# Sources gathered from the input and layer-normed as gathered rows; statistics of the second node table from the base pass and masked corrections

**Profiler page.** One profiled execution on the slowest core, in us unless ns is written; L12 is line 12 of the kernel. 1 busy time (PEld: TensorE's weight loads), 2 busy tenths in 40 slices (PEclk: granted clock), 3 DMA queues, 4 the chain that ended last, 5 costly groups with the idle time before them and its releaser, 6 DMA issues. The chain is left out here.

```text
span 2600.8 us, 25789 instructions
## 1 busy us (share of the span) xinstructions
PE 1688.0 (65%) x6768; PEld 909.8 (35%) x6768; DVE 1411.5 (54%) x1931; ACT 840.9 (32%) x1330; POOL 1758.7 (68%) x1663
## 2 busy tenths in 40 slices
PE   2405669976419997359997079891666756664665
PEld 1305543322103333323332034340333435553455
DVE  8934334422246664355664545562677766662676
ACT  3402246643200000038886000000455533441343
POOL 7677777777756777577777747776777737777000
PEclk8657879988759998679999589995788876675888
DMA  5557963322425442533334266552565544521757
GB/s 209 198 100 298 332 222 86 90 75 55 78 66 167 151 153 84 168 100 96 96 96 125 62 181 200 176 163 91 177 219 193 170 120 145 178 92 43 312 213 266
DMA packets 204650, 393.20 MB, mean 151 GB/s; under 512 B 55568, under 2 KB 114968, under 8 KB 204400
## 3 DMA queue, kind: packets, MB, share of 16 engines
q1 hardware_dynamic: 126110, 268.18, 30.3%
q0 software_dynamic: 53104, 59.19, 10.0%
q10 hardware_dynamic: 25314, 64.43, 7.2%
HBM read 258.81 MB, written 138.60 MB: 153 GB/s over the span
## 5 line engine op out<-in xcount | busy, mean ns | idle before, releaser
L936 POOL DMA_INDIRECT edge_channels<-table_x,gidx x400 | 399.4, 999 | 141.6 <-issue 140.0
L1518 POOL DMA_INDIRECT table_mean<-en_out,sidx x200 | 228.0, 1140 | 95.4 <-issue 59.7
L1766 POOL DMA_INDIRECT en_changes<-table_dy,gidx x200 | 225.2, 1126 | 74.8 <-issue 61.2
L989 POOL DMA_INDIRECT gs_rows<-table_x,gidx x200 | 203.5, 1018 | 79.3 <-issue 57.0
L1518 POOL DMA_INDIRECT table_dy<-gv_out,sidx x200 | 196.5, 983 | 87.7 <-issue 61.8
L1518 POOL DMA_INDIRECT table_x<-gv_out,sidx x200 | 196.5, 983 | 85.0 <-issue 56.0
L956 POOL DMA_INDIRECT gx_rows<-table_xt,gidx x200 | 210.5, 1052 | 61.0 <-issue 61.0
L1088 PE MATMUL bank<-edge_channels,wself 128*128 128x512 f32 x400 | 211.9, 655 | 23.1 <-DVE gl_self L1204 17.2
L1394 PE MATMUL bank<-gv_weighted,wout 128*64 128x512 f32 x400 | 205.8, 639 | 27.6 <-DVE gv_weighted L1435 27.4
L1096 PE MATMUL bank<-gl_difference,wedge 80*128 80x512 f32 x400 | 198.2, 618 | 0.0
L1204 DVE SCALAR_TENSOR_TENSOR gl_self<-bank,gl_self 128x512 f32<-128x512 f32 x200 | 134.3, 690 | 115.5 <-PE bank L1096 113.6
(11 more groups left out here) (257 smaller groups left out, 3712.6 us busy)
## 6 DMA issues: line engine op xcount, KB each, us to landing
gv_alpha<-alpha_row SPq DMA_DIRECT2D x400, 128.0 KB
h_sum<-in_x SPq DMA_DIRECT2D x13, 960.0 KB, 4.9
table_x<-h_out ACTq DMA_DIRECT2D x13, 960.0 KB, 3.7
gb_sums<-in_x SPq DMA_DIRECT2D x13, 960.0 KB, 7.8
gb_rows<-table_x ACTq DMA_DIRECT2D x13, 960.0 KB
table_xt<-gb_sums SPq DMA_DIRECT2D x13, 960.0 KB
table_x<-gb_next ACTq DMA_DIRECT2D x13, 960.0 KB, 12.2
ts_rows<-table_x ACTq DMA_DIRECT2D x13, 960.0 KB, 5.2
```

Source lines behind the costliest of these rows:

```text
L936: pool.indirect_dma_start(m["HT"][:, at:at + C], None, m["T"][0][:, :], bass.IndirectOffsetOnAxis(ap=m["gidx"][:, t, side:side + 1], axis= ...
L989: pool.indirect_dma_start(m["G"][i % AHEAD][:, j, :], None, m["T"][1][:, :], bass.IndirectOffsetOnAxis(ap=m["gidx"][:, t, 0:1], axis=0)).t ...
L1518: pool.indirect_dma_start(table[:, :], bass.IndirectOffsetOnAxis(ap=m["sidx"][:, t:t + 1], axis=0), OE[k][:, j, :], None, bounds_check=N - ...
L1766: pool.indirect_dma_start(G[p % RING][:, j, :], None, m["DY"][:, :], bass.IndirectOffsetOnAxis(ap=m["gidx"][:, t, 0:1], axis=0)).then_inc( ...
```

**Timings so far.**

| what | value |
|---|---|
| median time | 2604.42 us |
| profiled execution | 2602.82 us, span 2600.8 us |
| PE busy | 1688.0 us (65%) |
| DVE busy | 1411.5 us (54%) |
| ACT busy | 840.9 us (32%) |
| POOL busy | 1758.7 us (68%) |
| mean DMA rate | 151 GB/s |

**Reference program.**

```python
h = relu(layernorm(x))                       # node rows
for i in range(2):                           # two blocks
    g = relu(graph_norm(h_i))                # mean and variance over all 50,000 rows
    h_{i+1} = gatv2(g, src, dst, edge_attr)  # 4 heads; every node has a self loop too
x = x + h_2 + h                              # block output and residual
h = relu(layernorm(x)); x = x + edge_and_node_mlp(h)
```

**Modification.**

- Sources are gathered from the input x, 4 chunks ahead of the destinations, which still come from the normed table. Every chunk's gathered source rows get their layer norm within `gat_logits` of the first block: three short steps on VectorE (`centre`, `vary`, `scale`) and two on ScalarE (`square`, `root`). The same step forms x + h for the edges' sources, and SyncE stores it; all 200 gathers of x + h are gone, with the wait for them in `gat_softmax`.
- `table_stats` is gone. `gat_base` turns each unit's base upright with one more product and counts it. The rows that are destinations are corrected: in the first `gat_logits` the destinations' base is formed (`found`), masked to one edge for each destination and counted (`mask`); in `gat_values` the final rows are counted likewise (`count`). `norm_coefficients` joins the three.
- In the first `gat_logits` one PSUM bank now serves all turning, and the other holds `found`.

```diff
-GATHERED = 16 * 2 * CT
+GATHERED = 16 * CT
...
+LEAD = 4
...
                 gather_sources(nc, block, held, m, w)
-                table_stats(nc, block, held, m, 1)
-                meet(nc, held, "stats1", block.tensor, block.scalar, block.vector)
                 norm_coefficients(nc, block, held, m, "gn1", m["AB"], a["gn_weight"][1:2, :], a["gn_bias"][1:2, :],
-                                  a["gn_mean_scale"][1:2, :], shift=a["gat_bias"][0:1, :])
+                                  a["gn_mean_scale"][1:2, :], shift=a["gat_bias"][0:1, :], marked=True)
...
-def table_stats(nc, block, held, m, b):
...
+            if marked:
+                act.wait_ge(gone_over, 2)
+                act.dma_start(v[:, 9:13], m["marked_sums"][C:P, :]).then_inc(brought, 16)
...
+            if marked:
+                for n in range(2):
+                    nc.vector.bn_aggr(m["marked_sums"][C:P, 2 * n:2 * n + 2],
+                                      m["marked_stats"][C:P, n, :, :].rearrange("c n s -> c (n s)")).then_inc(gone_over, 1)
...
+            if marked:
+                dve.wait_ge(brought, 16)
+                means, variances, both = v[:, 9:13:2], v[:, 10:13:2], v[:, 13:15]
+                part, before = float(EP) / N, v[:, 15:16]
+                step(nc.vector.tensor_tensor(before, mean, mean, ALU.mult))
+                step(nc.vector.tensor_tensor(var, var, before, ALU.add))
+                step(nc.vector.tensor_tensor(both, means, means, ALU.mult))
+                step(nc.vector.tensor_tensor(both, both, variances, ALU.add))
+                step(nc.vector.tensor_tensor(before, v[:, 14:15], v[:, 13:14], ALU.subtract))
+                step(nc.vector.scalar_tensor_tensor(var, before, part, var, ALU.mult, ALU.add))
+                step(nc.vector.tensor_tensor(before, v[:, 11:12], v[:, 9:10], ALU.subtract))
+                step(nc.vector.scalar_tensor_tensor(mean, before, part, mean, ALU.mult, ALU.add))
+                step(nc.vector.tensor_tensor(before, mean, mean, ALU.mult))
+                step(nc.vector.tensor_tensor(var, var, before, ALU.subtract))
...
+        turn_bank, upright_bank, row_bank = m["bank"][0:2], m["bank"][2:4], m["bank"][4:8]
...
+                pe.wait_ge(counted, USES * i + before(u, 2) + 1 + USES)
+                p, w = (C, TAIL) if tail else (P, W)
+                nc.tensor.matmul(upright_bank[u % 2][0:p, 0:w], m["wmean"][0:p, 0:p], HC[u % 4][0:p, 0:w],
+                                 start=True, stop=True).then_inc(upright, 1)
...
+                    dve.wait_ge(upright, USES * i + u + 1 + USES)
+                    if tail:
+                        nc.vector.bn_stats(m["stats"][0:C, 2 * NSUB, :], upright_bank[u % 2][0:C, 0:TAIL]).then_inc(counted, 1)
+                    else:
+                        nc.vector.bn_stats(m["stats"][:, bass.ds((2 * i + k) * NB + q, 1), :],
+                                           upright_bank[u % 2][:, 0:W]).then_inc(counted, 1)
...
-        pool.wait_ge(m["xt_ready"], 1)
-        more(pool)
...
-def more_gathers(nc, held, m, ctx, stage, first, last):
...
+        def gather(c, side, table, landed):
...
+                at = t * P + side * C
+                pool.indirect_dma_start(m["HT"][:, at:at + C], None, table[:, :],
+                                        bass.IndirectOffsetOnAxis(ap=m["gidx"][:, t, side:side + 1], axis=0)
+                                        ).then_inc(landed[k], 16)
+
+        for c in range(NCH + LEAD):
+            if c < NCH:
+                gather(c, 0, a["x"], rows_landed)
+            if c >= LEAD:
+                gather(c - LEAD, 1, m["T"][0], landed)
...
-        more(pool)
...
+        turn_bank, base_bank = (banks[0:2], None) if back else ((banks[0], banks[0]), banks[1])
...
+                row = m["goes_back_row"] if back else m["last_row"]
+                sp.dma_start(CB[k][C:P, :], row[at].partition_broadcast(C)).then_inc(loaded[k], 16)
...
+            def keep_sums(i):
+                if 0 <= i < NCH:
+                    sp.wait_ge(joined, i + 1)
+                    sp.dma_start(m["XTS"][:, i * CT:(i + 1) * CT, :], XR[i % SUMS][:, :, :]).then_inc(sum_kept[i % SUMS], 16)
...
                     pe.wait_ge(landed[k], GATHERED * (i // 2 + 1))
-                    if i >= 2:
-                        pe.wait_ge(hidden, 2 * (i - 1))
+                    pe.wait_ge(joined, i + 1)
+                    if i:
+                        pe.wait_ge(hidden, 2 * i)
...
+            def found(i):
+                if i:
+                    pe.wait_ge(masked, i)
+                nc.tensor.matmul(base_bank[C:P, :], m["wrow"][C:P, :], chunk(i, slice(C, P)), start=True, stop=True).then_inc(based, 1)
...
             for i in range(NCH):
                 if i + 2 < NCH:
                     turn(i + 2)
                 if i + 1 < NCH:
                     project_self(i + 1)
+                    if not back:
+                        found(i + 1)
                 if i:
                     logits(i - 1)
                 project_edge(i)
...
+            def square(i):
+                if 0 <= i < NCH:
+                    act.wait_ge(rows_landed[i % 2], GATHERED * (i // 2 + 1))
+                    if i >= SUMS:
+                        act.wait_ge(sum_kept[i % SUMS], 16 * (i // SUMS))
+                    nc.scalar.activation(XR[i % SUMS][:, :, :], source_rows(i), ACT.Copy).then_inc(copied, 1)
+                    act.wait_ge(centred, i + 1)
+                    if i >= 2:
+                        act.wait_ge(varied, 2 * (i - 1) - 1)
+                    nc.scalar.activation(SE[i % 2][:, :, :], CE[i % NORM][:, :, :], ACT.Square).then_inc(squared, 1)
+
+            def root(i):
+                if 0 <= i < NCH:
+                    act.wait_ge(varied, 2 * i + 2)
+                    nc.scalar.activation(RE[i % NORM][:, 3, :], RE[i % NORM][:, 2, :], ACT.Sqrt).then_inc(rooted, 1)
...
             for i in range(NCH):
+                if not back:
+                    square(i + 5)
+                    root(i + 4)
                 if i + 2 < NCH:
                     prepare(i + 2)
 ...
+            def centre(i):
+                if 0 <= i < NCH:
+                    x, r = source_rows(i), RE[i % NORM]
+                    dve.wait_ge(rows_landed[i % 2], GATHERED * (i // 2 + 1))
+                    nc.vector.tensor_reduce(r[:, 0, :], x, AX, ALU.add).then_inc(meaned, 1)
+                    dve.wait_ge(meaned, 2 * i + 1)
+                    nc.vector.tensor_scalar(r[:, 1, :], r[:, 0, :], -1.0 / C, None, ALU.mult).then_inc(meaned, 1)
+                    dve.wait_ge(meaned, 2 * i + 2)
+                    if i >= NORM:
+                        dve.wait_ge(scaled, i - NORM + 1)
+                    nc.vector.tensor_tensor(CE[i % NORM][:, :, :], x, r[:, 1, :].unsqueeze(2).to_broadcast([P, CT, C]),
+                                            ALU.add).then_inc(centred, 1)
+
+            def vary(i):
+                if 0 <= i < NCH:
+                    r = RE[i % NORM]
+                    dve.wait_ge(squared, i + 1)
+                    nc.vector.tensor_reduce(r[:, 2, :], SE[i % 2][:, :, :], AX, ALU.add).then_inc(varied, 1)
+                    dve.wait_ge(varied, 2 * i + 1)
+                    nc.vector.tensor_scalar(r[:, 2, :], r[:, 2, :], 1.0 / C, EPS, ALU.mult, ALU.add).then_inc(varied, 1)
+
+            def scale(i):
+                if 0 <= i < NCH:
+                    r, x = RE[i % NORM], XR[i % SUMS][:, :, :]
+                    dve.wait_ge(rooted, i + 1)
+                    nc.vector.reciprocal(r[:, 3, :], r[:, 3, :]).then_inc(inverted, 1)
+                    dve.wait_ge(inverted, i + 1)
+                    dve.wait_ge(copied, i + 1)
+                    nc.vector.scalar_tensor_tensor(source_rows(i), CE[i % NORM][:, :, :], 0.0,
+                                                   r[:, 3, :].unsqueeze(2).to_broadcast([P, CT, C]), ALU.max, ALU.mult).then_inc(scaled, 1)
+                    dve.wait_ge(scaled, i + 1)
+                    nc.vector.tensor_tensor(x, x, source_rows(i), ALU.add).then_inc(joined, 1)
+
+            def norm(slot):
+                centre(slot + 5)
+                vary(slot + 4)
+                scale(slot + 3)
+
+            def mask(i):
+                dve.wait_ge(based, i + 1)
+                dve.wait_ge(loaded[i % RING], LOADED * (i // RING + 1))
+                if i >= 2:
+                    dve.wait_ge(tallied, i - 1)
+                nc.vector.tensor_tensor(MB[i % 2][C:P, :], base_bank[C:P, :], CB[i % RING][C:P, :], ALU.mult).then_inc(masked, 1)
+                dve.wait_ge(masked, i + 1)
+                nc.vector.bn_stats(m["marked_stats"][C:P, 0, i, :], MB[i % 2][C:P, :]).then_inc(tallied, 1)
...
             for i in range(NCH):
+                if not back:
+                    norm(i)
                 if i + 2 < NCH:
                     differ(i + 2)
+                if not back:
+                    mask(i)
                 if back and i + 3 < NCH:
```

(140 more changed lines are left out.)

**After the run.** Slower: a run takes 5.6% more time than it did.

The changed kernel takes 2751.49 us (median of 4 runs, 2747.31 to 2757.7) against 2605.43 us before, measured beside it: 1.0561 times, 95% interval 1.0538 to 1.0585, so 146 us slower. The profiled execution has a span of 2756.0 us, before 2600.8 us.

The account below looks back on a forecast made before the run. A closed VectorE-TensorE loop was to bound the first logits, 9.6 us times 50 being 480 us, ending near 868 instead of 690; 178 - 56 - 40 = 82 us slower gave 2686 us. Predicted 2680 us, range 2610 to 2735.

Parts of the forecast that it names:

- the removals: Statistics between 1060 and about 1135 shrink to coefficients, gaining 56 us; GpSimd-only waits behind both softmaxes vanish, about 18 and 22.
- The loop: First logits: norm, `differ`, mask, `found`, logits, edge products and `set_apart` wait in a ring; 9.4 to 9.6 us a slot.
- TensorE's part of the loop: First logits, each slot: four TensorE steps of about 0.9 us each, 3.6 us in all.
- The rest of the slot: First logits, beside TensorE's steps: VectorE's operations 2.9 us, `differ` held 0.8 longer, `differ` and mask 1.4, one `set_apart` 0.7.
- The base pass: Before the first logits: the extra product and count push its end from 355 to about 372 us.
- The lead-in: Between the base pass's end and the first logits' loop: 16 us.
- the values stage: Values stage: the extra counting hides under the scatters; no added time was put on it.
- The lower end: First logits: better overlap at 7.5 us a slot ends the stage at 763, time about 2580 us; range starts at 2610.
- the sum of 2686 us: Whole kernel: first logits end near 868 instead of 690; 178 - 56 - 40 = 82 us slower, 2686 us.

**Why the forecast was right in direction and too small.**

The forecast was 2680 us, the kernel takes 2751. It had the direction and the mechanism, and the removals nearly; one term of the sum, put at 3.6 us a slot, was 6.6 on average.

**The loop, right.** The forecast said that in each slot of the first logits VectorE's norm, `differ` and mask, TensorE's `found`, logits and edge products, and `set_apart` would follow each other in a closed loop. They do, 11.5 us a slot on average (12.49 in the traced one) where 5.06 us was the stage's own rate before. With `found` put behind the edge products, and all work kept, the slot is 6.7 us and the kernel takes 2506.07 us; with the mask put ahead of the norm instead it takes 2516.86 us. **The main cause of the slowdown is this order: the first logits' span from first to last `set_apart` grew from 316.7 to 566.2 us with it, and is 324.2 us without it.** The gathers no longer set the end of the stage in the change: they were issued by 668 us, some 280 us before it.

**TensorE's part of the loop, the step that failed.** The forecast put `found`, logits and two edge products at 0.9 us each, 3.6 us, from rows whose TensorE was full and had a granted clock of 1.00. In the loop it isn't full: it waits 1.3 to 3.4 us for the mask in most slots, and its clock is 0.64 over 100 us. From the end of the mask to the second `set_apart`, which is what the 3.6 us stood for, the traced slot took 5.43 + 1.71 = 7.1 us and the first 44 slots 6.6 on average. The clock accounts for nearly all of it: in the slots that had 1.00 throughout this part it took 4.14 us, only 0.5 over the forecast, and at 0.50 it took 7.70. The rest of the slot was put at 5.8 us and measured 5.35. Filling TensorE's wait with three products that nothing reads, order unchanged, raised the clock to about 0.9, brought this part to 3.27 + 0.86 = 4.1 us and the slot to 9.5 us, the 9.4 to 9.6 forecast, in most slots, and the kernel to 2674.18 us. So of the stage's growth of 249.5 us the clock makes at least 78.4 (566.2 - 487.8, by that run) and some 110 by an estimate (6.6 less 4.14 us in each of 44 slots); the remaining 140 are then the loop as it is at full clock.

The kernel before had shown a part of the price, in the same stage, where TensorE waited for gathers (window, busy us and records of each engine, then the clock):

```profile
600.00:700.00 100.00, 60.71 (x167) 19.87 (x166) 18.78 (x29) 29.98 (x44) 75.92 (x80) 0.81 0.35 67
```

TensorE's busy time for each record is 0.364 us here and 0.282 in the full window (100 us, 354 records). By that ratio the 3.6 us would have been about 4.6, an estimate, and the stage some 50 us longer: nearer, but only a third of what the term lacked. That the clock comes back with work agrees with the Trainium skill, TensorE: Matmul & The Clock Gate, Part 1: "the default state is throttled, and activity releases the throttle"; the run with the wait filled shows it, 0.64 to 0.91 in the same window.

**The removals, right.** The forecast gave 56 us for the statistics pass and 18 and 22 for the waits behind the two softmaxes; measured were 60.9, 23.8 and 29.1, 18 us more in all.

**The base pass, too dear by 15 us.** It was to grow from 355 to 372; it ended 1.6 us later. The extra product and count seem to fit under its transfers, which no run tests by itself: from 220 to 340 us these moved 338 to 362 GB/s in stretches of 20 us, and 281 to 395 before. TensorE's clock there rose from between 0.74 and 0.84 in the kernel before to between 0.91 and 1.00.

**The lead-in and the values stage, right.** The forecast had 16 us of lead-in behind the base pass and then the first slot, by its terms about 24 us up to the first `set_apart`; measured were 26.1. The values took 0.9 us more: the extra count hides as forecast.

**The range.** The lower end allowed for a loop that overlaps better; above the sum of 2686 us it left 49, about 1 us a slot, where 1.9 were needed (11.5 instead of 9.6). With 11.5 us a slot the same sum gives 178 + 95 - 96 = 177 us. The base pass, 15 us cheaper, and the removals, 18 us larger, bring that to 144, against the measured 146; so two errors the other way made the miss smaller than the failed term.

**What to carry to other kernels.**

Before adding a step between two engines, write down each engine's order for one slot and look for a closed ring of waits: a product that waits for this slot's vector result must not stand ahead of the products that the same vector engine needs to end its slot. Moving one product past its neighbours was worth 245 us here (2751.49 to 2506.07), and the same change that was 5.6% slower became 4.0% faster. A busy TensorE isn't a full one: where it will wait in every slot, price its steps at both levels of the clock (4.14 and 7.70 us here) and leave the range room for the lower one.

**What the runs showed of the hardware.**

TensorE's busy share hid both the waits and the clock: 85% in the slow stage and 95% in the one with `found` moved, though the second works off 299 records in 100 us and the first 167. The share of its weight loads hid it too, 29.4 against 31.3%, for a load of the edge weights took 241 ns on average over both blocks in the change and 189 with `found` moved. The Trainium skill, Perfetto Trace Analysis, Identifying the Most-Contended Engine, warns that the matmul share is no good measure of how close a kernel is to its roofline, and points to the share of peak arithmetic (MFU) and to the weight loads' share. Of the two shares of busy time neither told these stages apart here; the count of records and the granted clock did.

Idle work paid: 147 products that nothing reads made the kernel some 77 us faster, as the loop's other products took less time at the higher clock (the edge product's record 666 ns on average over both blocks, 804 in the change). The clock wasn't bound to the wait in the moment: within the traced slot it stood at 1.00 through the wait and at 0.50 in most of the work behind it, and in 6 of the first 44 slots it stayed at 1.00 there.
